# A layer of attention and experts on one core: new step orders for five engines and a new PSUM bank table

## The diff under test

Only two tables of letters and digits change: the order of the steps on the five engines, and the PSUM bank of each TensorE step. Each string keeps its letters in number; only their sequence is new. The new tables were written with a higher price on each change of TensorE's tile shape. The functions `steps_of` and `places_of` turn the tables into instructions and are unchanged. Of the bank table the first and last lines are shown.

```diff
@@ -111,28 +111,28 @@
 
 ORDER = dict(
     PE=(
-        "pxPxxxjjjjxxxjmjmmjxmmjxmxJmmxJmmmxJxmmJxmsmJxmsmmsssJmssmJmsssmxssmssmssmsssvmssssvmsssmsvmmJmmsssv"
-        "msssmvvssmmssrssmvsmssssmssmsvmsssmvmsssrrssmmssvmssvsmssvssmvmssmsvssmvmsmssvmsssvmsmssmssmsssmsvmm"
-        "sssvsssmvmsmsssmrssmssmvmssmssvmsmssvmsmssvsssssssvvsssssssvmvssmvsmssrsssmmsrsmsssvmmsssvmsssvsmmss"
-        "vssmmssvssmvmsmssmsvssmsvmsssmvsmssvmsssmvssmssmrssssmvssmvmmssssrvsssssvmssvvmssmeasssrresssasmssss"
-        "EEssmemsvmssssvmsmsvvmssEessmvvmssmssmsrreEyssmssaymmssEyaemsssvssmvmmssyaEssmyssmmvvemssssvmmssvsss"
-        "mvmssemssEaareevmsssyssssmvmssssEEssvmssssvmssvmsmssvemssmvmssvssmsseEvvssmEaeEssvssssssryEeassssvvs"
-        "sssyssssssyaessssssvvvssvssssssEyaeEassssvvvvErryayaaayyyy"),
+        "pxxPxjjxjjxjxxmjjmmmxmmjxxmmmJxJxmmJmmmxJmxJssmxmmssJssmsmJmsssmsssmxsmsssssmvmmsssvvssmmmsJsmmsssvs"
+        "mssmsvvmsssrsmssmssssmsvmmsssvsmsssmvmssrrsmssvmmssvssvmssmssvmsssmvsmsvsmsvmsssmvsmssmssmsmsssmvmss"
+        "svmsssmmsssvssmssrmsmssvsmssmvmsssmvmmsssvsmssssvssssvssssmvsssvsmsssrsmssmvsmsrmmssvmssvmsssvmmsssv"
+        "mssmssvsssmssvmssmvsmmsssvmmsssvsmsvmsmssvsmsmssrssssvmmsssvsmssmrssvsssmvssssvvmsssmeersssrssamssaE"
+        "EmssvsmssevssmssvmssvmssmvvmmsseEEssmmyssaerssmssyssmmsayEmsservsssmvssmeEvmmayyssmssvmssmvsmmsssvsm"
+        "msssvasmssssrEsmseeysmsaeEmssEvsmsvssssmvvmssssvvsssmvmsssmemssvmssmvvssssEEreessssvssssEaEeeyEassss"
+        "vssssvvsssssyassssssvvvssssssreyssayassssvvvvyrEEyaaaayyyy"),
     ACT=(
-        "xNxNxNlxlzNjjxzzlNlxjNjjNxNzlxjjzzxzxlzJjxzJzxlJlxJzszxJxsssslssJJssxsssssssssslssssssssvlJssssssvss"
-        "sssssssssslsssssvsssssslsssssssvssssssssssssssssssssslssssssvsssssslsssssssssssssssssssvssssssssssGs"
-        "ssssssssssssssslsssvssssssssssssssssssssssvssssssssssssssvsssssssvssesssaessasssssssssesssssvsssessv"
-        "ssssessssassaessssssssassssesssssssssvssseasaeessssssssssssssssssssssssvsssseesssseassssssssasssesss"
-        "ssssssssassssvesssssssssasessassvaaaa"),
+        "xNxNxNllxzjNxjzzlxxlNjNjNNzjjjxlzzxxlzJzxxjzzJJlxlzxJJssxsslssszJJssssssxsssssssssvssslJssssslsssvss"
+        "ssssssssssssssssvssssllsssssvssssssssssssssssssssssslsssvssssssssssssssssssslssssssssssssvssssssssss"
+        "sssssssslsssssssGsvsssssssssssssssssssssssvsssssssssssssssssvssssssvssseessssassssassssessssssssvvss"
+        "essssaessssssssasessssseassssssssssssssvassssssseesasesssssssssssssssvsssssesssssseessssssseseaassss"
+        "ssssssssvsasssssssssssseassssssavaaaa"),
     DVE=(
-        "nWnzzpzznPjjnjjmjjmmjmmmMjmmmmmmmMmmmmmMmmmmmmmmMmmmmmmmmMmrmbmmmmmmmrrbbmmmmmMmmmmmmmmmmmmMmmmmrmmm"
-        "bmmmmmmMgmmmrbmmrbmMmmmMmmmmmmMmmmmmMmmmmmrmbmmmrGbmmmeMrrbbemEEmmmemmmEmemmmrrbbEyemymmMEymemmmyEmy"
-        "mmmemmmmmErMebeemymmEEmmmmmmmmEeemMEeErybEeyyeyEEeErbrbyyyyyy"),
+        "nWnzpzzznPjjjnjjjjmmmmmmMmmmjmmmMmmmmMmmmmmmmmMmmmmmmmmmMmmrmbmmmmmmmrrbbmmmMmmmmmmmmmmmmmmMmmmmrbmm"
+        "mmmmmmmMgmmrbmmmmmmmrbmmMmmmMMmmmmmmmMmmmmrbmmmmrGbmmmrMeebmEmrEmbemmmmmmEemEmyermbymmMEymrbemmEmmey"
+        "mymmmmmmmMrEmbeeymmEEmmmemmmmemmMErEeebEeEyEeyrybrbyEeEyyyyyy"),
     POOL=(
-        "nnnjjllnjjlljjRljMljllMqqlMsqssslMqsslsMsqsslsssssMqlqssMsllsMssqsMMsslMssMscccssssMsEssEssEssEMEssE"
-        "sMsEsssEEMEEEssEsEEE"),
+        "nnnjjllnjjljlRjllMjjlMlqMqsslsMqssslsMssqlsqssslssMlqqsssMlssMqlsssMlsMMcsssMcssscssMEssEssEEsssEMEM"
+        "sEssssEsEMEEEsssEEEE"),
     SP=(
-        "kkkkktkukktutukktuktuktuktuktuttkukcccutututuwwwwwtuyywyytuwwwtuyyywywywwwwwyyyyyyy"),
+        "kkkkkktuktkutuktutkuktuktkuktuktkucctuctututuwwwyywwtuwyyytuwwtywuwyywwywwwwyyyyyyy"),
 )
 KINDS = dict(W="largest", p="range", P="scales", n="moments", N="spread", R="deviations", z="norm", x="turned", j="project", J="projected", q="rotated", l="parts", k="stacks", m="maxima", M="rows",
              t="rows_turned", u="rows_placed", s="scores", v="product", r="untwisted", b="quotients", g="rank", G="weigh", c="cast", e="experts",
 BANKS = (
-    "01-23140231014556201624506702560427670460136451036512035162350162503215071340753401-523402-532057324"
...
-    "5701273450172310457-1-03-2450673240524367----0213010234010")
+    "012-3102431201501353750273406345306420654250156420675672406245706452760457623506234--012640102614501"
...
+    "-4051--02314506123754--012356701235657123----5712314061701")
```

More of the change, by code:

```diff
@@ L143 @@
 BANKS = (
-    "01-23140231014556201624506702560427670460136451036512035162350162503215071340753401-523402-532057324"
[L145 to L149, removed]
-    "5701273450172310457-1-03-2450673240524367----0213010234010")
+    "012-3102431201501353750273406345306420654250156420675672406245706452760457623506234--012640102614501"
+    "24561--2451604172014560124067-026704-62301243670245-60-416207140672-046-720-40672-04672045720475-204"
+    "7-504720456723460126401-02164-02364-02645-604523-0145-601235607-61073406123-06123067-367-0673-06234-"
+    "0236452013467-0345-703567-05734-703-43601-03152701234715034-01345012-314521374--03475234701567016304"
+    "7136430267-01256-05762570--24701670235012341725307023517012456107234-12634-1547412537-1563-516345-12"
+    "4671-21630452106341025731024756230-25073--20457--0172-04572604572450--2345601263405-2346105213240536"
+    "-4051--02314506123754--012356701235657123----5712314061701")
 FILLED = dict(range=1, turned=1, project=1, projected=1, maxima=2, scores=1, product=1, untwisted=1, experts=1, factors=1, flat=1, output=1)
```

## What the kernel has to compute

```python
xn = _layernorm(x, axis=-1)
x = x + attention(xn, wq, wk, wv, wo) + experts(xn, router_w, w1, w2, w3)

# attention
attn = einsum('bhqd,bhkd->bhqk', rope(q), rope(repeat(k))) / sqrt(16)
attn = softmax(where(causal_mask, -inf, attn))
out  = einsum('bhqk,bhkd->bhqd', attn, repeat(v)) @ wo

# experts (bfloat16 products, top 2 of 8)
h = silu(xb @ w1) * (xb @ w3)
out = sum over the two experts of weight * (h @ w2)
```

## The kernel as it stood

| what | value |
|---|---|
| median of 3 runs | 270.36 us (269.01 to 270.63) |
| the profiled execution's own time | 267.47 us |
| its span in the trace | 265.7 us |
| TensorE busy | 246.9 us (93%) |
| VectorE busy | 218.5 us (82%) |
| ScalarE busy | 215.5 us (81%) |
| GpSimd busy | 124.1 us (47%) |
| granted TensorE clock, all slices | 9 tenths or more |
| share of the chain that ended last: TensorE, VectorE, ScalarE | 58%, 12%, 7% |

### One profiled run, no edit

One profiled execution on the slowest core, in us unless ns is written; L12 is line 12 of the kernel. 1 busy time (PEld: TensorE's weight loads), 2 busy tenths in 40 slices (PEclk: granted clock), 3 DMA queues, 4 the chain that ended last, 5 costly groups with the idle time before them and its releaser, 6 DMA issues.

```text
span 265.7 us, 7755 instructions
## 1 busy us (share of the span) xinstructions
PE 246.9 (93%) x3015; PEld 112.8 (42%) x3029; DVE 218.5 (82%) x312; ACT 215.5 (81%) x518; POOL 124.1 (47%) x255
## 2 busy tenths in 40 slices
PE   6857999899899998999999899999999999999996
PEld 5423455444343323334333344355434423553474
DVE  3945999989999999999999889999989978631342
ACT  1799999997888888898979699765768887899821
POOL 7485758986854661170711845543105205424310
PEclk9999999999999999999999999999999999999999
DMA  7656235051120205000067000230112010233024
GB/s 230 208 115 124 63 72 120 9 126 43 26 62 7 60 7 47 19 9 4 12 111 243 21 5 6 43 22 20 27 43 60 9 23 0 47 97 84 20 41 140
DMA packets 43859, 16.11 MB, mean 61 GB/s; under 512 B 38064, under 2 KB 43312, under 8 KB 43824
## 3 DMA queue, kind: packets, MB, share of 16 engines
q1 hardware_dynamic: 43136, 14.84, 24.2%
q10 hardware_dynamic: 688, 0.79, 0.9%
HBM read 4.46 MB, written 2.10 MB: 25 GB/s over the span
## 4 chain that ended last, share of the span: by engine, by line
PE 58%; DVE 12%; ACT 7%; POOL 6%; DMA 6%; issue 6%; SPq 3%; ACTq 0%; POOLq 0%; DVEq 0%
PE ps L822 20%; PE ps L803 10%; DVE PM L664 9%; PE ps L785 7%; PE ps L861 5%; PE ps L842 4%; ACT PR L551 3%; PE ps L859 3%; SPq L346 2%; PE ps L758 2%; DMA STACKS<-MT 2%; PE ps L831 2%; PE ps L779 2%; POOL PR L459 2%; DMA STACKS<-MIXED 1%
## 5 line engine op out<-in xcount | busy, mean ns | idle before, releaser
L551 ACT ACTIVATE PR<-ps 128x512 f32<-128x512 f32 (+1 forms) x320 | 154.5, 575 | 21.5 <-PE ps L803 20.9
L664 DVE TENSOR_REDUCE PM<-ps 128x2 f32<-128x1024 f32 (+2 forms) x144 | 161.1, 1160 | 12.6 <-PE ps L785 10.9
L822 PE MATMUL ps<-PR,VA 128*32 128x512 f32 (+3 forms) x768 | 75.8, 494 | 0.6 <-POOL PR L459 0.2
L459 POOL TENSOR_SCALAR_AFFINE_SELECT PR<-PR 128x512 f32<-128x512 f32 x64 | 39.8, 638 | 66.3 <-ACT PR L551 66.2
L803 PE MATMUL ps<-STACKS 64*64 64x512 f16 (+3 forms) x768 | 67.3, 332 | 3.2 <-DMA STACKS<-MT 1.7
L785 PE MATMUL ps<-STACKS 64*64 64x512 f16 (+7 forms) x768 | 55.2, 319 | 0.9 <-ACT PR L551 0.5
L803 PEld LDWEIGHTS ps<-STACKS 64*64 64x64 f16 x768 | 27.1, 105 | 38.7 <-ACT PR L551 19.2
L822 PEld LDWEIGHTS ps<-PR,VA 128*32 128x32 f32 x768 | 18.1, 108 | 29.7 <-issue 25.0
L785 PEld LDWEIGHTS ps<-STACKS 64*64 64x64 f16 x768 | 20.9, 106 | 18.3 <-issue 6.3
L474 POOL TENSOR_TENSOR HB<-MIXED,GATE 128x512 bf16<-128x512 f32 x16 | 16.6, 1042 | 22.5 <-DVE MIXED L716 15.6
L758 PE MATMUL ps<-WP,XT 128*128 128x392 f32 x64 | 24.5, 510 | 2.3 <-ACT XT L497 2.3
(11 more groups left out here) (93 smaller groups left out, 248.8 us busy)
## 6 DMA issues: line engine op xcount, KB each, us to landing
X<-x SPq DMA_DIRECT2D x8, 256.0 KB, 6.3
out<-X SPq DMA_DIRECT2D x16, 128.0 KB, 1.8
MIXED<-w SPq DMA_DIRECT2D x3, 512.0 KB, 4.6
STACKS<-MT SPq DMA_DIRECT2D x64, 2.0 KB
WP<-w_proj ACTq DMA_DIRECT2D x1, 392.0 KB, 4.3
WO<-wo ACTq DMA_DIRECT2D x1, 256.0 KB, 6.5
STACKS<-MIXED SPq DMA_TRANSPOSE x16, 3.3
MT<-MPW SPq DMA_TRANSPOSE x16, 2.5
```

Of the source, the lines that this page charges most:

```text
L459: mask = g.affine_select(out=blk, in_=blk, compare_op=ALU.is_ge, fill=0.0, base=0, pattern=[[0, GRP], [1, P]], channel_multiplier=-1)
L551: a.activation(PR[:, k % RING, j, 0:width], bank(step)[:, 0:width], ACT.Exp, scale=scale_bits).then_inc(s_exp, 1)
L664: v_.tensor_reduce(maxima, two_banks(step)[:, :, 0:spots * wide_].rearrange("p h (s n) -> p h s n", n=wide_), AX.X, ALU.max).then_inc(m_ma ...
L822: mm = t_.matmul(o_bank(o)[VW * j:VW * (j + 1), CHUNK - width:CHUNK], VA[:, b * KVH + grp, kb, :], PR[:, n % RING, j, at:at + width], star ...
```

## On the chip

Change in run time: +1.2%.

The new order is slower. Its median is 271.92 us (271.3 to 274.71, 6 runs) against 269.53 us (268.38 to 270.63, 6 runs); the ratio is 1.0122, with an interval from 1.0088 to 1.0156. Of the time before that is about 3.3 us; the medians themselves differ by 2.4 us. An execution over 1.5% longer than the fastest of its kernel counts as slow and enters no ratio. The profiled execution took 271.3 us, with a span of 269.3 us, where the one before had 265.7.

The account below looks back on a forecast made before the run. The prediction took TensorE to bound the kernel; +0.2 us for shape changes, -1 for waits and +0.5 at the end gave about -0.3 us, no change. It forecast 270.0 us, range 266.2 to 273.8.

Parts of the forecast that it names:

- the shape changes would hardly differ: TensorE's tile-shape changes: about 213 before and 215 after, at 0.12 us each, a difference of only +0.2 us.
- the change can act only through shape changes and waits, as the operations stay the same: TensorE, busy 246.9 of 265.7 us: same operations, so only the number of tile-shape changes and waits can matter.
- the waits would come out a little better, by 1 us: TensorE's waits: a better order could win perhaps 2 us, a worse one add as much; entered as -1 us.
- three waits of 5.0 us in all: Waits named for TensorE: 2.3 us on turned tiles, 1.7 on rows of maxima, 1.0 on exponentials; called small.
- the strongest way to slower: TensorE against ScalarE's exponentials or an unread bank, several jobs at once: +4 to 5 us; slower by over 1%: 0.23.
- the end would cost 0 to 1 us: Last two E steps close before the last outputs, their gating and transposing DMA just fitting: 0 to +1 us, entered +0.5.

Follow-up runs that it names:

- the new rest: Order before for the first 38 us, then the new order and its banks, four bank digits changed; against the kernel before: ratio 1.0206 (1.0127 to 1.0285).

## Review

### Why the prediction was wrong

**The main cause.** The new order is 1.2% slower, mainly because TensorE has too little to do from 24 to 28.5 us, and its granted clock then falls to 1.2 GHz. It does two projections early and then waits 0.70, 0.48 and 1.42 us in a row; in the profiled executions the clock averaged 0.57 from 28 to 32 us, where it had been 1.00. With 20 idle transposes in these waits, and no step moved, the kernel went from 1.0122 to 1.0026 of the one before, so that 2.6 of 3.3 us came back. The steps right behind the waits, from the fourth maxima step to the end of the eighth projection, took 2.89 us at full clock, where they had taken 4.17. The same kind of filling in the kernel before won nothing (1.0023, interval 0.9989 to 1.0058).

**That the shape changes would hardly differ: right.** The prediction counted 213 and 215 at about 0.12 us each, hence +0.2 us. The traces count 214 and 216, without the two small steps at the start, and 4 and 8 score matmuls behind a change take 0.34 and 0.56 us in both. The Trainium skill, "TensorEngine Tiling (Array Packing)", section "Key Properties", says that a change of the tiling mode drains TensorE; this trace agrees that a change costs time, about 0.12 us by an estimate from these rows (0.34 less the 0.22 that 4 more take).

**That the change can act only through shape changes and waits, as the operations stay the same: this step failed.** The sum was +0.2 us for changes, -1 for waits and +0.5 at the end, -0.3 in all, and it had no term for the same matmuls taking longer. In the profiled executions TensorE's idle time, span less busy time, hardly moved, 18.8 us before and 18.5 after; its busy time grew from 246.9 to 250.8 us. Of these 3.9 us at most 1.7 are the half clock from 28 to 32 us; where the others lie was not worked out. The median of 271.92 us lies inside the stated range, 266.2 to 273.8, only because the range was wide: the sum pointed the other way.

**That the waits would come out a little better, by 1 us: not borne out.** The idle time fell by 0.3 us. The prediction read three waits of 5.0 us in all and took an idle microsecond for a microsecond. What mattered was where the idle time lies. The fourth maxima step began at 27.72 us before and at 28.55 after, 0.8 us behind. Then the clock was at half, and eight projections and six maxima steps were done at 30.43 us before and at 32.72 after, 2.3 us behind. The sum could have had a term for this only from asking which stretch of the new order leaves TensorE loose. The two strings show where the projections moved, with "mjmmj" before and "mjjmmm" after around the first maxima.

**That the strongest way to slower would be TensorE running up against ScalarE's exponentials in several jobs, at 275 us: wrong in kind.** The waits of score matmuls on exponentials fell from 1.0 to 0.2 us in the profile. ScalarE and banks do play a part, but among the projections and maxima at the start, where the second maxima step waited 0.70 us on ScalarE's copy.

**That the end would cost 0 to 1 us: borne out in part.** The profiled execution has no wait named for TensorE after 240 us. Another execution of the new kernel waited 1.3 us there for the last transposing DMA, more than the upper bound, with the last two E steps close before the outputs.

**What stays open.** With the three waits filled, the new order is still 0.26% above the one before, by an interval that nearly touches 1, about 0.7 us. Whether that is the fillers, the end or something else was not settled. And the half clock seen in the profiled execution, 1.7 us, is less than the 2.6 us that filling won: the six executions of the new kernel had mean granted clocks of 0.980 to 0.994, so some lost more than the profiled one, but where they lost it was not traced in each. The mean clock doesn't separate the two orders either. It was 0.988 over these six, 0.997 over the ten with filled waits, and 0.991 over 39 executions of the kernel before (0.980 to 1.000), whose profiled execution was one of the few at 1.00. So the kernel before mostly loses clock too, and filling its own waits raised its clock to 0.996 with nothing won in time. What a lost microsecond of clock costs seems to depend on where it is lost: a second execution of the new kernel also ran at 0.62 from 8 to 12 us, where the first had 1.00, and came to its first maxima step only 0.19 us later (22.04 against 21.85 us). Where the kernel before loses its clock was traced only with changes in it, with fillers and with the new rest, and there it lay at 8 to 12 us too (0.57 and 0.62).

### What to carry to other kernels

Read a wait of TensorE with its neighbours: several short waits in a row can cost more than their sum. Here 2.6 us of waits were followed by 1.7 us lost at half clock. When an order of steps is changed, look for the stretch where filler work (here a projection between two maxima) was moved away, and look at the granted clock by windows of a few microseconds; an average over the span, 0.994 in the profiled execution, hides it. A few matmuls that nobody reads, put into such waits, tell cheaply whether the clock or the wait is what costs. Judge them by the time and not by the mean clock: in the order before they raised the clock and won nothing.

### What the runs showed of the hardware that was not expected

The clock fell behind three short waits: the longest was 1.42 us, and the three together 2.6 us of the 3.5 us from 25.0 to 28.5 us. In the kernel before it stayed at 1.00 behind a single wait of 1.98 us that ended at 18.84 us. The Trainium skill, "TensorE: Matmul & The Clock Gate", section "A second HAM failure mode: psum-queue depth-cycling", says of a kernel that cycles through PSUM banks that brief idle pauses between its groups of matmuls were frequent enough to send the clock back and forth; this trace agrees so far as the clock averaged 0.57 after such a stretch, here once.

How much is lost differs between executions of the same steps: in this stretch 1.7 us in two traced executions of the new kernel, and 3.4 us in one of a kernel that has the new order up to 41 us and the old one behind.
